# Five stacked products per output tile, token weights in pieces, a split end, and a rewritten order of steps in an eight-core vision tower

**Profile.** The page is one execution under the profiler, slowest core; times in us unless marked ns, Lnnn a source line. Parts: engine busy times, 40 slices in busy tenths (PEclk is TensorE's granted clock), DMA queues, the critical chain, the costliest instruction groups (busy, mean ns, idle before and its releaser), DMA issues. The chain is left out here.

```text
span 513.8 us, 11752 instructions; the slowest of 8 cores (507.3 to 513.8 us)
## 1 busy us (share of the span) xinstructions
PE 459.7 (89%) x4184; PEld 325.3 (63%) x4184; DVE 400.5 (78%) x1000; ACT 382.5 (74%) x836; POOL 263.2 (51%) x266
## 2 busy tenths in 40 slices
PE   3657568899999999999999999999999998998995
PEld 3533445656577767866786668666877674765564
DVE  3538989878887998699859986999789968864653
ACT  3268698588958986898699868996899768735531
POOL 4186757415764465436564656455654632752332
PEclk9866868989999999999999999999999999998999
DMA  7943522020006000230023002400120003000100
GB/s 218 299 123 93 117 81 93 3 97 1 1 3 184 29 2 1 95 119 3 2 97 117 3 1 66 147 1 2 30 91 2 3 3 117 2 2 2 54 1 29
DMA packets 11035, 29.96 MB, mean 58 GB/s; under 512 B 1648, under 2 KB 2736, under 8 KB 10976
## 3 DMA queue, kind: packets, MB, share of 16 engines
q1 hardware_dynamic: 10976, 29.20, 17.9%
HBM read 24.25 MB, written 2.48 MB: 52 GB/s over the span
## 5 line engine op out<-in xcount | busy, mean ns | idle before, releaser
L614 POOL TENSOR_TENSOR fh_lo<-fh,fh_hi 128x384 f16<-128x384 f32 (+1 forms) x96 | 92.5, 965 | 123.8 <-ACT fh_hi L835 123.6
L1085 DVE SCALAR_TENSOR_TENSOR conv<-xpad,cols,conv 128x392 f32<-128x392 f32 x96 | 78.7, 820 | 5.6 <-ACT conv L694 3.1
L1670 PE MATMUL down<-down_hi,fh_hi 128*128 128x192 f16 (+1 forms) x300 | 74.0, 247 | 5.2 <-DVE acc L1292 4.1
L1672 PE MATMUL down<-down_hi,fh_lo 128*128 128x192 f16 (+1 forms) x300 | 73.8, 246 | 0.0
L1671 PE MATMUL down<-down_lo,fh_hi 128*128 128x192 f16 (+1 forms) x300 | 73.8, 246 | 0.0
L835 ACT ACTIVATE fh_hi<-fh 128x384 f16<-128x384 f32 (+1 forms) x96 | 50.3, 524 | 11.6 <-DVE fh L1278 8.3
L1292 DVE SCALAR_TENSOR_TENSOR acc<-down,comb,acc 128x192 f32<-128x192 f32 (+1 forms) x75 | 28.8, 413 | 19.5 <-PE down L1672 18.7
L801 ACT ACTIVATE decay<-cum_all,ncum 98x196 f32<-98x196 f32 x96 | 43.0, 448 | 0.8 <-DVE wgt L1121 0.6
L828 ACT ACTIVATE ft<-gate 128x384 f32<-128x384 f32 (+1 forms) x56 | 27.5, 492 | 19.9 <-PE gate L1653 11.9
L1121 DVE SCALAR_TENSOR_TENSOR wgt<-decay,gm 98x588 f32<-98x588 f32 x48 | 38.6, 807 | 0.6 <-ACT decay L802 0.2
L1278 DVE TENSOR_TENSOR fh<-ft,up 128x384 f32<-128x384 f32 (+1 forms) x56 | 31.0, 554 | 8.1 <-ACT ft L828 6.7
(11 more groups left out here) (294 smaller groups left out, 1527.5 us busy)
## 6 DMA issues: line engine op xcount, KB each, us to landing
patches<-in_patches SPq DMA_DIRECT2D x14, 576.0 KB, 5.4
cum_all<-cum_scratch SPq DMA_DIRECT2D x24, 300.1 KB
out<-acc SPq DMA_DIRECT2D x8, 288.0 KB, 5.3
acc<-h SPq DMA_DIRECT2D x7, 288.0 KB, 2.5
patches<-in_patches SPq DMA_DIRECT2D x6, 192.0 KB, 6.6
cum_all<-in_w SPq DMA_DIRECT2D x2, 547.0 KB, 9.5
ft<-in_experts_gate SPq DMA_DIRECT2D x2, 384.0 KB, 4.0
fh<-in_experts_up SPq DMA_DIRECT2D x2, 384.0 KB, 3.4
```

Of the source, the lines that this page charges most:

```text
L614: gp.tensor_tensor(fh_lo[:, e % 2, k, c], fh[:, (t - 1) % 2, c], fh_hi[:, e % 2, k, c], ALU.subtract).then_inc(flo_ready.sem, 1)
L1085: ins = V.scalar_tensor_tensor(out, xpad[:, k, :, tap:tap + TOKENS], col["conv_w"][:, TAPS * k + tap:TAPS * k + tap + 1], out, ALU.mult, A ...
L1670: M(out, hi, down_hi[:, w], start=(k == 0), stop=False, skip_group_check=True)
L1672: ins = M(out, lo, down_hi[:, w], start=False, stop=(k == NF - 1), skip_group_check=True)
```

**Starting point.**

| what | before |
|---|---|
| time, median of 2 runs | 514.62 us (514.23 to 515.01) |
| the profiled execution | 515.48 us, span of its slowest core 513.8 us |
| spans of the eight cores | 507.3 to 513.8 us |
| PE busy over the span | 459.7 us (89%) |
| DVE, ACT, POOL busy | 400.5, 382.5, 263.2 us |
| PE busy from 150 to 200 us | 49.20 of 50 us, granted clock 1.00 |
| PE busy from 300 to 350 us | 49.37 of 50 us, granted clock 1.00 |
| PE busy from 20 to 30 us | 2.52 of 10 us, granted clock 0.58 |
| PE busy from 30 to 40 us | 6.81 of 10 us, granted clock 0.67 |
| PE busy from 40 to 50 us | 6.72 of 10 us, granted clock 0.55 |
| PE busy from 60 to 80 us | 13.55 of 20 us, granted clock 0.59 |
| DVE busy from 50 to 60 us, 60 to 80 us | 9.86 of 10 us, 17.25 of 20 us |
| DMA share from 10 to 20 us | 0.99 |

**Task.**

```python
h = patches @ tok_W.T + tok_b + tok_pos                  # 196 tokens of 768 -> 192, per image
def attn(x):                                             # called on layernorm(h)
    xn = layernorm(x) * ln_w + ln_b
    z, xBC, dt = split(xn @ in_proj_w)                   # 384, 512, 6
    x_, B, C = split(silu(causal_conv1d(xBC, conv_w, conv_b)))
    y = selective_scan(x_, softplus(dt + dt_bias), -exp(A_log), B, C) + x_ * D
    y = y * silu(z)
    y = rmsnorm(y) * rms_w @ out_proj_w                  # 384 -> 192
    return x + (y * sigmoid(xn @ gate_w + gate_b)) @ out_w + out_b
h = h + attn(layernorm(h))
def ffn(x):                                              # called on layernorm(h)
    shared = (silu(x @ sg) * (x @ su)) @ sd              # 192 -> 384 -> 192
    p = sigmoid(x @ router_w + routing_bias)             # best two of three experts, scores normalised
    return shared + sum_over_chosen(weight * expert(x))
out = h + ffn(layernorm(h))
```

**Change tried.** The stacked rows: the second part of the gated activation is kept by token with its high half on one half of the partitions and its low half on the other (`gated_hl`), and the matching 64 weight rows stand twice, so that each output tile takes five matmuls on the whole tile. The token weights come in six loads, each next to the patches that it meets, and are split piece by piece. Ten products of zeros run on TensorE before the first patches. The bias products stand behind the first norm in the list, and the waits for the biases move from the bias step itself to the first reader. One copy less is made of the second norm's transposed rows. The down products of the last expert of the last group go in two parts, the first two thirds before the last hidden tile is ready, in two PSUM banks; the last store goes in three. An exponential of a constant is set into the first turn on ScalarE, and all three lists are rewritten: in ORDER `store` now stands ahead of `ow0`, and so ahead of `cpart` and `d31`.

```diff
-OUTW = NI * MODEL + 3 * MODEL
+OUTW = NI * MODEL + 2 * MODEL
...
 ORDER = """
-    embed0 cb0 embed1 norm1 f0 cb1 g1 h0 g0 f1 xn1 w0 h1 xt3 w1 xt2 f2 comb0 cb2 h2 f3 xt0 cb3 h3 w2 ta comb1 tb
-    comb2 w3 cb4 comb3 f4 cb5 f5 xt1 dt w4 h4 w5 d00 y0 y1 soft0 soft1 y2 h5 soft2 x0 f6 s0 s1 s2 comb4 comb5 conv0
-    comb6 f7 d01 h6 comb7 x1 h7 comb8 soft3 x2 comb9 soft4 d10 f8 oa conv1 soft5 h8 gate gb ob f9 soft6 glow soft7
-    d11 h9 conv2 soft8 ss soft9 ow0 h10 f10 f11 soft10 ow1 h11 norm2 soft11 ga f12 d20 split z0 cum xn2 d21 z1 d30
...
+    embed0 embed1 cb0 norm1 f0 g1 cb1 h0 g0 f1 xn1 xt3 h1 xt2 w0 comb0 f2 h2 comb1 w1 cb2 f3 ta comb2 h3 tb xt0 cb3 w2
+    w3 f4 cb4 cb5 f5 dt xt1 w4 h4 w5 comb3 d00 y0 y1 y2 comb4 h5 soft0 x0 s0 f6 comb5 s1 comb6 conv0 soft1 f7 h6 d01
+    comb7 h7 comb8 s2 x1 x2 comb9 d10 f8 oa soft2 soft3 conv1 soft4 gate ob h8 soft5 gb f9 soft6 glow soft7 h9 soft8
+    soft9 conv2 d11 soft10 ss h10 store ow0 f10 f11 ow1 z0 h11 soft11 norm2 f12 d20 cum split ga xn2 d21 z1 cpart d30
+    t2a t2b bc d31 z2 base conv3 route keep
...
+WARM = 10
...
-    embed0@0 scales@0 embed1@0 biasa@0 bias@0 norm1@0 wproj@0 piece0@0 piece1@0 xn1@0 piece2@0 ta@0 tb@0 dt@0
-    piece3@0 piece4@0 soft0@0 piece5@0 soft1@0 x0@0 piece6@0 z0@0 soft2@0 z1@0 x1@0 soft3@0 split@1 x2@0 conv0@0
-    soft4@0 z2@0 gb@0 soft5@0 soft6@0 piece7@0 bc@0 soft7@0 soft8@0 soft9@0 piece8@0 soft10@0 base@0 soft11@0
-    conv1@0 cum@0 cpart@0 conv2@0 piece9@0 piece10@0 conv3@0 cb0@0 embed0@1 embed1@1 xt2@0 xt1@0 xt3@0 norm1@1 cb1@0
-    g0@0 g1@0 ga@0 w0@0 xt0@0 xn1@1 cb2@0 cb3@0 w1@0 split@2 wout@0 w2@0 w3@0 cb4@0 y0@0 ta@1 tb@1 cb5@0 y1@0 w4@0
...
+    scales@0 embed0@0 embed1@0 norm1@0 biasa@0 bias@0 wproj@0 piece0@0 xn1@0 piece1@0 ta@0 piece2@0 tb@0 piece3@0
+    piece4@0 piece5@0 dt@0 x0@0 soft0@0 z0@0 piece6@0 z1@0 soft1@0 soft2@0 x1@0 split@1 soft3@0 x2@0 soft4@0 conv0@0
+    soft5@0 soft6@0 soft7@0 soft8@0 bc@0 z2@0 gb@0 piece7@0 soft9@0 piece8@0 base@0 soft10@0 soft11@0 conv1@0 cum@0
+    cpart@0 piece9@0 conv2@0 ga@0 piece10@0 conv3@0 embed0@1 embed1@1 cb0@0 xt2@0 norm1@1 g0@0 cb1@0 g1@0 w0@0 cb2@0
+    xn1@1 cb3@0 xt1@0 xt3@0 w1@0 wout@0 xt0@0 ta@1 split@2 cb4@0 w2@0 w3@0 tb@1 cb5@0 y0@0 y1@0 w4@0 x0@1 w5@0 x1@1
...
+        last_ps = down_ps, gate_ps[0]
         half_of = [slice(n * (KP * MAIN // HALVES), (n + 1) * (KP * MAIN // HALVES)) for n in range(HALVES)]
+        tok_of = [slice(k * MODEL, (k + 1) * MODEL) for k in range(KP)]
         first_of = [slice(k * MAIN, (k + 1) * MAIN) for k in range(KP)]
         gated_part = slice(0, T), slice(T, GATED)
+
+        halves_b = [(slice(0, KB), slice(KB, 128), slice(T, T + B_FROM), slice(2 * T, 2 * T + B_FROM)),
+                    (slice(KB, 128), slice(0, KB), slice(T, GATED), slice(2 * T + B_FROM, 3 * T))]
...
+                if g < GROUPS - 1:
+                    sp_eng.wait_ge(down_free.sem, down_free.at(g, SEQS * EXPERTS))
+                    sp_eng.dma_start(D["out"][g], acc[:, 0:FULL, :].rearrange("p j n -> p (j n)")).then_inc(stored.sem, 16)
+                    return
+                sp_eng.wait_ge(down_free.sem, down_free.at(g, SEQS * EXPERTS - 1))
+                sp_eng.dma_start(D["out"][g][:, 0:2 * MODEL], acc[:, 0:2, :].rearrange("p j n -> p (j n)")).then_inc(stored.sem, 16)
                 sp_eng.wait_ge(down_free.sem, down_free.at(g, SEQS * EXPERTS))
-                sp_eng.dma_start(D["out"][g], acc[:, 0:FULL, :].rearrange("p j n -> p (j n)")).then_inc(stored.sem, 16)
-                if g == GROUPS - 1:
-                    sp_eng.dma_start(D["out_rest"], acc[0:RESTS, FULL, :]).then_inc(stored.sem, 16)
+                sp_eng.dma_start(D["out"][g][:, 2 * MODEL:FULL * MODEL], acc[:, 2:FULL, :].rearrange("p j n -> p (j n)")).then_inc(stored.sem, 16)
+                sp_eng.dma_start(D["out_rest"], acc[0:RESTS, FULL, :]).then_inc(stored.sem, 16)
...
-            sp_eng.dma_start(tok_raw, D["tok_w"]).then_inc(s_tok, 16)
             for k, part in enumerate(first_of):
+                sp_eng.dma_start(tok_raw[:, tok_of[k]], D["tok_w"][:, tok_of[k]]).then_inc(s_tok[k], 16)
                 sp_eng.dma_start(patches[:, part], D["patches"][0][:, part]).then_inc(first_in[k], 16)
...
-                for rows in (slice(0, KB), slice(KB, 128)):
-                    A(fb_twice[rows, c], mix("t2b", g)[0:KB, c], ACT.Copy)
+                A(fb_twice[KB:128, c], mix("t2b", g)[0:KB, c], ACT.Copy)
...
+                if g == 0:
+                    act.wait_ge(bias_ready, 1)
                 A(xpad[:, k, :, TAPS - 1:], mix(u, g)[:, 0:T].rearrange("p (s t) -> p s t", s=SEQS),
...
-                part = gated_part[k]
-                A(gated_hi[:, part], gated[:, part], ACT.Copy).then_inc(gated_hi_ready.sem, 1)
-                if k:
-                    A(gated_rest_hi[:, :, rest_of(g)], gated_rests(gated), ACT.Copy).then_inc(gated_rest_ready.sem, 1)
+                if k == 0:
+                    A(gated_hl[:, G_HI], gated[:, gated_part[0]], ACT.Copy).then_inc(gated_hi_ready.sem, 1)
+                    return
+                for rows, _, src, dst in halves_b:
+                    ins = A(gated_hl[rows, dst], gated[rows, src], ACT.Copy)
...
-                A(gated_rest_lo[:, :, rest_of(g)], gated_rests(gated_lo), ACT.Copy).then_inc(gated_rest_ready.sem, 1)
+                A(gated_rest[:, :, rest_of(g)], gated_hl[:, :].rearrange("p (n t) -> p n t", n=3)[:, :, MAIN:T],
+                  ACT.Copy).then_inc(gated_rest_ready.sem, 1)
...
+            def load_exp(g):
+
+                act.wait_ge(s_cols, 16)
+                A(exp_table[:, :], col["dt_bias"][:, 0:1], ACT.Exp, scale=0.0)
...
-                act.wait_ge(bias_ready, 1)
...
-            dve.wait_ge(s_tok, 16)
-            V.tensor_copy(tok_hi[:, :], tok_raw).then_inc(tok_split, 1)
-            dve.wait_ge(tok_split, 1)
-            V.tensor_tensor(tok_lo[:, :], tok_raw, tok_hi[:, :], ALU.subtract).then_inc(tok_split, 1)
+            V.memset(warm[:, :], 0.0).then_inc(warm_ready, 1)
             for k, part in enumerate(first_of):
+                dve.wait_ge(s_tok[k], 16)
+                V.tensor_copy(tok_hi[:, tok_of[k]], tok_raw[:, tok_of[k]]).then_inc(tok_split, 1)
+                dve.wait_ge(tok_split, 2 * k + 1)
+                V.tensor_tensor(tok_lo[:, tok_of[k]], tok_raw[:, tok_of[k]], tok_hi[:, tok_of[k]], ALU.subtract).then_inc(tok_split, 1)
                 dve.wait_ge(patch_hi.sem, patch_hi.at(0, k + 1))
                 V.tensor_tensor(pat_lo[:, part], patches[:, part], pat_hi[:, part], ALU.subtract).then_inc(patch_lo.sem, 1)
...
-                dve.wait_ge(bias_ready, 1)
...
-                part = gated_part[n]
                 dve.wait_ge(gated_hi_ready.sem, gated_hi_ready.at(g, n + 1))
-                V.tensor_tensor(gated_lo[:, part], gated[:, part], gated_hi[:, part], ALU.subtract).then_inc(gated_lo_ready.sem, 1)
+                if n == 0:
+                    V.tensor_tensor(gated_hl[:, G_LO], gated[:, gated_part[0]], gated_hl[:, G_HI],
+                                    ALU.subtract).then_inc(gated_lo_ready.sem, 1)
+                    return
+                for rows, other, src, dst in halves_b:
+                    ins = V.tensor_tensor(gated_hl[other, dst], gated[rows, src], gated_hl[rows, dst], ALU.subtract)
+                ins.then_inc(gated_lo_ready.sem, 1)
...
+                src = last_ps[s] if (g, e) == (GROUPS - 1, EXPERTS - 1) else down_ps
                 for j in range(2 * s, min(2 * s + 2, late_tiles(g))):
                     m = 128 if j < FULL else RESTS
-                    ins = V.scalar_tensor_tensor(acc[0:m, j, :], down_ps[0:m, (j % 2) * MODEL:(j % 2 + 1) * MODEL],
+                    ins = V.scalar_tensor_tensor(acc[0:m, j, :], src[0:m, (j % 2) * MODEL:(j % 2 + 1) * MODEL],
...
-                pe.wait_ge(tok_split, 1)
+                pe.wait_ge(warm_ready, 1)
+                for _ in range(WARM):
+                    M(down_ps[:, 0:MAIN], warm[:, 0:128], warm[:, 0:MAIN], start=True, stop=True, skip_group_check=True)
                 for k in range(KP):
+                    pe.wait_ge(tok_split, 2 * k + 1)
                     pe.wait_ge(patch_hi.sem, patch_hi.at(0, k + 1))
                     products(hi, tok_hi, k, start=(k == 0))
-                    if k == 0:
...
-                passes = ((gated_hi, outw_hi), (gated_hi, outw_lo), (gated_lo, outw_hi))
                 if g == GROUPS - 1:
-                    pe.wait_ge(gated_rest_ready.sem, gated_rest_ready.at(g, 2))
+                    pe.wait_ge(gated_rest_ready.sem, gated_rest_ready.at(g, 1))
+                wa, wb = (slice((NI + n) * MODEL, (NI + n + 1) * MODEL) for n in range(2))
                 for j in range(2 * s, min(2 * s + 2, late_tiles(g))):
                     m = ROWS[j]
                     out = mix(u, g)[0:m, (j % 2) * MODEL:(j % 2 + 1) * MODEL]
                     if j == FULL:
```

(88 more changed lines are left out.)

32 lines of the change are left out of this document (13 added, 19 removed).

**Outcome.** Slower: a run takes 6.0% more time than it did.

| what | before | after |
|---|---|---|
| time, median of all executions | 515.73 us | 545.73 us |
| ratio, 95% interval | | 1.0598 (1.0565 to 1.0631), slower |
| span of the profiled core | 513.8 us | 546.9 us |
| PE, DVE, ACT, POOL busy | 459.7, 400.5, 382.5, 263.2 us | 468.0, 429.4, 385.5, 267.3 us |
| a middle turn, profiled core | 53.61 us | 59.64 us |

What follows compares the result with a forecast made beforehand. TensorE was taken to bound the turns between (busy 49.37 of 50 us), with a chain through all engines in the first 80 us. Start 5.5, output rows 3.3 and end 2.5 us sum to 11.3 us: 503.3 us, range 497 to 509.5.

Steps and rivals of the forecast that it cites:

- price of zero for the rewritten order: All lists: the rewritten order was priced at zero, as TensorE has under 1 us per 50 to give back there.
- strongest way to the other side: Middle turns: early store holds its queue, decays start late; 2 us in six turns, 12 us, about 516 us; slower by over 2% 0.03.
- The start: First 80 us: norm ahead of the biases, nearly all of 4.9 us between residual rows and statistics goes; 5.5 us with token weights.
- that VectorE's wait for the bias products goes: Start: with the norm first, VectorE no longer sits in the bias step before the statistics; nearly all of 4.9 us goes.
- The token weights in pieces: Start: first product some 2 us sooner, counted as 1 us because transfers are saturated from 10 to 20 us.
- The output rows: Output products of each group: 18 places become 15 and shape switches go; 0.4 us a group, 3.3 us in eight groups.
- The end: Last down products: two banks, two thirds of the products done early and a smaller last store; 2.5 us.

**Why the prediction was wrong.**

Forecast were 503.3 us and a gain of 11.3 us; the kernel got 30 us slower, 545.73 against 515.73 us. The main cause is the rewritten middle list, ORDER. With all three lists as before the change and all else new the kernel took 517.24 us, and with ORDER alone as before a middle turn took 53.4 to 53.9 us on every core. The step that failed is the price of zero for the rewritten order: TensorE had under 1 us in 50 to win there, but the prediction looked at what a new order could give and not at what it could take. A middle turn went from 53.61 to 59.64 us on the slowest core, in two parts.

1. The place of the store, 3.4 us a turn on the slowest core, 2.1 us as the median of the eight. It now stands ahead of the step that spreads the cumulative sums in SyncE's list, and that queue waits in the store for the last down product. The sums then reach ScalarE late, it stands up to 3.9 us ahead of its decays, VectorE and TensorE behind it, and TensorE's granted clock falls to 0.66 for some 5 us. With the store alone put back the turn took 56.28 us and the kernel 538.18 us, 7.6 us less; moved early in the kernel before, it took that one from 514.89 to 527.53 us, ratio 1.0223 (1.014 to 1.0305). The prediction named this as its strongest way to the other side, with 2 us a turn and 12 us in all; the mechanism was right and the size near it. (With its gains that makes 515.3 us, not the 516 us that it gives.) What failed was its weight, a chance of 0.03 for slower.

2. The order of all other steps, 2.85 us a turn (56.28 us with the store put back, 53.43 us with the old lists). VectorE's instructions with their inputs in SBUF now more often begin while GpSimd works, and last until it is done: VectorE was busy for 426.6 us with the store put back and 402.3 us with the old lists, with the same instructions. TensorE waited for its accumulations, 8.6 us in four turns, where it was 3.0 us in five with the old lists. This was not seen in the prediction at all. Cutting GpSimd's low halves to 64 of 384 columns, with all lists as they were, took VectorE from 426.6 to 394.5 us, the turn from 56.28 to 52.57 us and the kernel from 538.18 to 513.93 us. That the standing beside GpSimd costs such times is shown by this; that it is all of the 2.85 us is not. The cut also removes standing that the old lists had, and with the softplus and routing steps moved back to their old neighbours the turn grew to 59.22 us while VectorE was busy for only 3.7 us more, so what the new order makes each engine wait for has a share too. No single step carries it: with only the first part of the list in its old order the turn was 55.06 us, with only the second 55.50 us.

3. The start, forecast at 4.5 us won for the norm ahead of the biases, was lost too. The step that failed: that VectorE's wait for the bias products goes. It only moved: the statistics started at 19.99 instead of 22.33 us, but the bias step stayed ahead of the weight splits and of the shift of the norm, so the rows began at 29.74 instead of 27.05 us. With the old lists otherwise and the bias steps behind the shift they began at 26.25 us, and the kernel took 512.53 us, 2.4 us below the kernel before (514.96 us beside it) and 4.7 us below the old lists alone. So another place of the step wins about half of what was forecast; the rest of the distance to the old lists is what they had lost at the start themselves, which leads to the next point.

4. The token weights in pieces, forecast at 1 us: the first product began at 4.37 instead of 8.01 us, the last group of six at 13.01 instead of 13.80 us, so 0.8 us. It was lost again at once. The last patches' split on ScalarE came at 14.79 instead of 13.65 us, and TensorE, done earlier, stood 2.77 us for it instead of 0.83 us. Behind that stop the granted clock was 0.52 (16.4 to 19.5 us), where it had been 1.00 (10 to 20 us): the products of the last patches ran six in 1.17 us instead of 0.68 us and the residual rows were complete at 19.96 instead of 17.42 us, 2.5 us of the wait that the norm was to win. With the old lists, in whose profile the clock stayed at 0.50 from 20 to 30 us, the bias products took 8.00 instead of 4.39 us and the rows began at 32.45 us. The prediction has no term for this. The stop alone doesn't decide the clock: on another core of the kernel with the old lists TensorE stood 2.79 us at this place and the clock stayed at 1.00 until 21.2 us. That the longer stops have a share in it, and that twelve issues instead of seven are why the patches came late, is argued from their order in time, not tried.

5. The output rows, forecast at 0.4 us a group: ow0 took 0.99 instead of 1.27 us and ow1 0.58 instead of 0.66 us, so 0.36 us on TensorE, as forecast. It doesn't show in the turn: 53.43 us with the old lists lies within the 53.34 to 53.70 us of the cores of the kernel before. VectorE's low halves of the gate grew from 9.5 to 13.4 us in all there, and to 17.1 us in the kernel after.

6. The end, forecast at 2.5 us: 0.75 us. The first two thirds of the last products were to run ahead of the last hidden tile. They use the bank of the expert before, whose accumulation ended at 539.70 us, and by 539.77 us GpSimd had finished the last hidden tile as well. The products began at 539.85 us, so the split let nothing start early; what is gone is the wait of 0.84 us for the accumulation between the two halves.

Even with lists that do no harm the forecast was out of reach: all of the new data path with the old lists took 517.24 us, 0.4% above before, and with the bias steps placed last 512.53 us, 9 us above the forecast.

**What to carry to other kernels.**

When a list that several engines walk is rewritten, price each moved step by the queue that it blocks: a wait that moves ahead of an unrelated transfer delays that transfer, and a wait for a slow result costs nothing only when it stands behind all that is needed sooner. Read the mean durations of small VectorE instructions as well as the idle times: a 0.15 us instruction that lasts 0.9 us is a wait that no table of waits shows. Where such waits follow from meeting GpSimd, taking work from GpSimd paid more here (24 us) than moving single steps. And work that starts earlier on TensorE can end in a longer stop (2.77 instead of 0.83 us here) with a lower granted clock behind it (0.52 instead of 1.00): count the gain at the end of the stretch behind it, not at its first product.

**What the runs showed of the hardware.**

A VectorE instruction that reads two tensors from SBUF and begins while GpSimd is in a tensor instruction that reads SBUF stands until that has ended, and counts as busy. In the kernel with the store put back, timeline of both:

```profile
348.03 0.92 POOL L632 TENSOR_TENSOR fh_lo<-fh,fh_hi 128x384 f16<-128x384 f32 x1 [1.10 <-ACT fh_hi L866]
348.04 0.92 DVE L1271 TENSOR_TENSOR rs<-rs 128x6 f32<-128x6 f32 x1
348.88 0.54 DVE L1309 SCALAR_TENSOR_TENSOR fh<-ft,up 128x384 f32<-128x384 f32 x1
```

The routing step on 6 elements lasts as long as GpSimd's instruction, 0.92 us. The one of its eight instances in this kernel that met no GpSimd instruction took 0.15 us, the other seven 0.54 to 1.03 us. An instruction that takes one input from PSUM, as that of `fh` does, is not held: in this kernel it took 552 ns in the mean of 19 that began beside GpSimd work and 553 ns in that of 21 others. Its mean over the run was 556 ns with the old lists and 552 ns here, where the routing step's went from 271 to 788 ns. The Trainium skill, page "SBUF — State Buffer", section "Who interferes with whom", says that a VectorE instruction with two SBUF inputs contends with a GpSimd instruction that reads SBUF, and that the one that issued first holds the shared pair of ports for its whole length; these rows agree, with 0.92 us for 0.17 us of work. By the same section a tensor_scalar instruction can take the shared pair too and so contend, and the scaling of the reciprocal roots (`rinv`, 128x3) agrees: 894 ns in the mean with the store put back, 439 ns with the old lists, 169 ns where no GpSimd work was beside it.

The cost is not tied to a step: with the routing and softplus steps moved away, the convolution's mean rose from 780 to 909 ns.

The granted clock of TensorE fell in these traces behind stops of 2.5 to 2.8 us: to 0.66 over 5 us in a middle turn (matmuls of 384 columns 0.53 us each, 0.33 us later), and at the start to 0.52 over 3.1 us. A stop alone doesn't decide it: on core 6 of the kernel with the old lists TensorE stood 2.79 us at the start and the granted clock was 1.00 from 16.3 to 21.2 us, where on core 4 it was 0.60 from 16 to 20 us behind a stop of 2.49 us.
